# The split of W2 moved to ScalarE's tables and VectorE's lists, and the expert choice cut 96 and 32 graphs

## The chip, the cores and the metric

The kernel runs on one core of a Trainium2 chip. The core has TensorE (PE, matrix products), VectorE (DVE), ScalarE (ACT), GpSimd (POOL) and SyncE (SP), each with a queue of its own that runs in order; they wait for each other through semaphores. The metric is the device time of one execution, in microseconds. The kernel before takes 685.44 us (median of 3 runs, 685.24 to 685.61).

## The reference, cut to what matters

```python
x = x + relu((adj * d_row * d_col) @ (layernorm(x) @ gnn_W.T + gnn_b))    # 128 graphs of 128 nodes, 128 features
xt = layernorm(x).reshape(16384, 128)
probs = softmax(xt @ Wr + br)                  # 8 experts
top_p, top_idx = top_k(probs, 2); weights = top_p / top_p.sum()
xn = layernorm(xt)                             # per expert: xn * ln_g + ln_b
h = gelu(xe @ W1 + b1)                         # 128 -> 512, exact gelu
y = h @ W2 + b2                                # 512 -> 128
out = x + sum over the 2 chosen experts of weights * y
```

All inputs and outputs are float32.

## The kernel before

**Stage one, the graphs.** The 128 graphs are taken in 32 units of 4. A software pipeline (`steps`) lets every engine run a part of several units in one step: DVE takes statistics and degrees, POOL raises them to the power -1/2 and adds the graph term to x (L577, L584), ACT scales and copies, PE multiplies, SP loads and stores. The last steps hold only the later parts of the last units.

**The weights.** Each expert's W1, with the layernorm gain folded in by `products` on PE, and W2 are held in `wts` as two float16 halves: a high half (the rounded value) and a low half (what is left). Four pieces of code make them. ACT's `halves(k)` writes the high half of W2 of expert k+1 (L810) and scales `w2_f` in place (L812); it also copies the high half of W1 of expert k-1 out of PSUM (L815). POOL's loop behind its steps (L592 to L595) writes the low halves of W2. DVE's `low_of_w1` (L1159 to L1162) writes the low halves of W1, which also frees the PSUM bank that `products` of a later expert waits for: product 4 waits for three of them, product 5 for four.

**The routing.** `top_two(half, part)` finds the two best experts of half of the graphs in 5 parts (128 partitions x 64 graphs x 8 experts, so 512 elements in a row). The first half's parts run on DVE at the start of steps 33 to 37 of the pipeline, the second half's behind the steps, between the `low_of_w1` calls. Then come a one-hot table over 28 expert pairs (L1238), counts on PE (L970), their copy by ACT (L834), totals (L1246), and eight rounds of counting (L1289 to L1300, with L844 on ACT and L995 on PE) that give each token a slot in lists of 128 tokens. ACT writes wide constant tables for this: `iota_q` in pieces between its `halves`, then `graph_before` (L831), `iota_lo` and `iota_ge` (L836, L837).

**Stage two, the lists.** 155 tiles of 128 tokens with two experts each (27 of the tiles hold only part of the work). POOL gathers a tile's rows by an indirect DMA (L701), DVE normalises them (`normal_x`, L1414), PE transposes (L1036), ACT and DVE split the result into halves (L861, and `low_x`, L1352), PE multiplies with W1, ACT applies gelu twice (L870, L872), DVE takes the low half `hid_l` (L1434), PE multiplies with W2 two tiles later, and DVE combines. The numbers of the first six tiles come first (`numbers`, `tokens`), those of the others go through a transpose on PE and arrive in `rest_i` (L1430), for which POOL's seventh gather waits. The order of all queues is written out by hand.

Of the kernel before, what the change touches and what calls it, by code (L numbers as in the profile page):

```python
# [8 lines left out]
ALU = mybir.AluOpType  # L9
ACT = mybir.ActivationFunctionType  # L10
AX = mybir.AxisListType

P = 128
# [13 lines left out]
def ge(eng, sem, count, most=None):  # L27


    if isinstance(count, int) and most is not None:  # L30
        count = min(count, most)
    if not isinstance(count, int) or count > 0:
        eng.wait_ge(sem, count)
# [83 lines left out]
def gnn_moe(nc, x, adj, gnn_w, gnn_b, wr, br, ln_g, ln_b, w1, b1, w2, b2, out):  # L117
# [57 lines left out]
    def places_of(u):  # L175

        return len(experts_of(u))
# [21 lines left out]
    with ExitStack() as ctx:  # L199
# [261 lines left out]
        def _(pool):  # L461
# [127 lines left out]

            steps(pool, RING_A, UNITS, STAT2, step)  # L590

            for e in range(E):  # L592
                pool.wait_ge(w2s_ok, e + 1)
                pool.tensor_tensor(wts[:, e, W2L:W2L + H], w2_f[:, e, :], wts[:, e, W2H:W2H + H],
                                   ALU.subtract).then_inc(w2l_ok, 1)  # L595


            made = [0]

            def then(ins):  # L600
# [135 lines left out]
        def _(act):  # L736
# [32 lines left out]
            def step(t):  # L769
# [30 lines left out]
                    act.activation(x1T[:, r % 2], bank[3][:, :], ACT.Copy).then_inc(x1T_ok, 1)  # L800
                if isinstance(t.i, int) and t.unit(0)[0] == 2:
                    small_weights()
                if isinstance(t.i, int) and t.unit(0)[0] >= W_STEP - 1:
                    halves(t.unit(0)[0] - W_STEP)

            def halves(k):
                if 0 <= k + 1 < E:
                    if (k + 1) % (E // 2) == 0:
                        act.wait_ge(w2_ld[(k + 1) // (E // 2)], 16)
                    act.activation(wts[:, k + 1, W2H:W2H + H], w2_f[:, k + 1, :], ACT.Copy,  # L810
                                   scale=WSCALE).then_inc(w2h_ok, 1)
                    act.activation(w2_f[:, k + 1, :], w2_f[:, k + 1, :], ACT.Copy, scale=WSCALE).then_inc(w2s_ok, 1)  # L812
                if 0 <= k - 1 < E:
                    act.wait_ge(mix_ps, k)
                    act.activation(wts[:, k - 1, W1H:W1H + H], bank[W1_BANK[k - 1]], ACT.Copy).then_inc(w1h_ok, 1)  # L815
# [6 lines left out]
            for k in range(first, E):  # L822
# [13 lines left out]
            act.activation(iota_lo[:, :, :], low_no[:, :].unsqueeze(2).to_broadcast([P, P, WB]), ACT.Copy).then_inc(wide_ok, 1)  # L836
            act.activation(iota_ge[:, :, :], iota_hi[:, :].unsqueeze(2).to_broadcast([P, LISTS + 1, DVE_HI]),  # L837
                           ACT.Copy).then_inc(wide_ok, 1)
            act.wait_ge(slot_ok, 1)

            for n in range(ROUNDS):
# [38 lines left out]
        def _(pe):  # L880
# [119 lines left out]
                      stop=True).then_inc(tiles_ps, 1)  # L1000

            pe.wait_ge(w1l_ok, E)
            pe.wait_ge(w2l_ok, E)
            pe.wait_ge(b2_ok, 3)
            pe.wait_ge(table_ok, 1)

# [36 lines left out]
            for u in range(TILES + 2):  # L1043
# [21 lines left out]
                if u >= 2:  # L1065
                    v = u - 2
                    pe.wait_ge(hl_ok, v + 1)
                    ge(pe, res_ok, v - 1)
                    for n in range(places_of(v)):
                        o = bank[6 + v % 2][:, n * D:(n + 1) * D]  # L1070
                        mm(o, ones_2[:, :], weight(v, n, B2), True, False)
                        for j in range(HJ):
                            high = weight(v, n, W2H + j * P)
                            mm(o, hid_h[:, v % 3, n, j], high, False, False)
                            mm(o, hid_h[:, v % 3, n, j], weight(v, n, W2L + j * P), False, False)
                            last = mm(o, hid_l[:, v % 3, n, j], high, False, j == HJ - 1)
                    last.then_inc(y_ps, 1)

        @block.vector
        def _(dve):  # L1080
# [7 lines left out]
            def step(t):  # L1088
# [67 lines left out]
                if isinstance(t.i, int) and t.unit(0)[0] == 4:  # L1156
                    low_biases()

            def low_of_w1(e):  # L1159
                dve.wait_ge(w1h_ok, e + 1)  # L1160
                dve.tensor_tensor(wts[:, e, W1L:W1L + H], bank[W1_BANK[e]], wts[:, e, W1H:W1H + H],  # L1161
                                  ALU.subtract).then_inc(w1l_ok, 1)  # L1162
# [11 lines left out]
            def then(ins):  # L1174

                made[0] += 1
                ins.then_inc(link, 1)
                dve.wait_ge(link, made[0])
# [1 line left out]
            s = {n: t[:, :] for n, t in sm.items()}  # L1180

            def top_two(half, part):
                gs = slice(half * B // 2, (half + 1) * B // 2)
                lg, big, is_it, iota = logits[:, gs, :], wide[:, gs, :], mask[:, gs, :], iota_e[:, gs, :]
                per_e = lambda ap: ap[:, gs].unsqueeze(2).to_broadcast([P, B // 2, E])
                h = {n: t[:, gs] for n, t in sm.items()}
                if part == 0:
                    then(dve.tensor_tensor(lg, lg, br_all[:, :].unsqueeze(1).to_broadcast([P, B // 2, E]), ALU.add))
                if part == 1:
                    then(dve.tensor_reduce(h["m1"], lg, AX.X, ALU.max))  # L1190
                    then(dve.tensor_tensor(is_it, lg, per_e(sm["m1"]), ALU.is_equal))
# [12 lines left out]
            def first_half(k):  # L1204
                if k == 0:
                    dve.wait_ge(pool_ok, 2)
                    dve.wait_ge(lg_ok, UNITS // 2)
                top_two(0, k)

            steps(dve, RING_A, UNITS, SCALED, step)  # L1210
# [204 lines left out]
                                  tile_row[:, r, D:D + 1], ALU.subtract, ALU.mult).then_inc(xn_ok, 1)  # L1415

            numbers(slice(FIRST, LISTS))
            normal_x(0)
            normal_x(1)
            tokens(slice(FIRST, LISTS))  # L1420
            low_x(0)
            low_x(1)
            normal_x(2)
            normal_x(3)
            for u in range(TILES):
                k = places_of(u)
                z_u = banks[:, 2 * (u % 2):2 * (u % 2) + k, :].rearrange("p n (j t) -> p n j t", t=P)
# [10 lines left out]
                    normal_x(u + XN)  # L1438
                if is_gated(u):
                    gate(u)  # L1440
                if u >= 2:
                    combine(u - 2)
                if 0 <= u - at_extra[EXTRAS] - 3 < HEAD:
# [22 lines left out]
```

## Time and profile before

| what | value |
|---|---|
| median of 3 runs | 685.44 us |
| the profiled execution's own time | 685.41 us |
| its span, first to last instruction | 683.7 us |
| PE busy | 603.4 us (88%) |
| DVE busy | 570.6 us (83%) |
| ACT busy | 510.6 us (75%) |
| POOL busy | 505.2 us (74%) |
| mean granted TensorE clock | 0.947 |

The profiled execution is the source of every single duration; its time is 1.7 us longer than its span, and is the median of the runs to within 0.03 us. The trace can be read as a timeline (start, duration, engine, line, operation, and in brackets how long the engine stood idle before and what released it), as busy time per stretch, or as the chain of work that ended last. In the chain, stage two is almost only PE from 251 us on; the stretch of about 163 to 245 us is almost only DVE.

### The profile page before, as it was taken

The numbers are of one execution on the slowest core, as the hardware profiler recorded it, in microseconds if no ns is written. First come the engines' busy times: TensorE is split into PE (matmuls) and PEld (weight loads), VectorE is DVE, ScalarE is ACT, GpSimd is POOL, SyncE is SP. The second block draws the span as 40 slices with busy tenths as digits, with TensorE's granted clock in tenths as the row PEclk, the third lists the DMA queues.
The fourth block names the chain that finished last, engine by engine and source line by source line (L and its number), as shares of the span: only waits on it lengthen the run. The fifth ranks groups of instructions, "written<-read, shape, count | busy, mean of one in ns | idle before, by whom it ended". The sixth has DMA issues, their size and how long they took to land.

```text
span 683.7 us, 23992 instructions
## 1 busy us (share of the span) xinstructions
PE 603.4 (88%) x8611; PEld 565.7 (83%) x8611; DVE 570.6 (83%) x1925; ACT 510.6 (75%) x952; POOL 505.2 (74%) x509
## 2 busy tenths in 40 slices
PE   3688878778775569999999999999999999999994
PEld 2577778777214469999999999999999999999994
DVE  6699998887999958888888888888888888888874
ACT  3988888888748647777777777777777777777772
POOL 8999989888759454677767776777767767776773
PEclk9999999999755579999999999999999999999998
DMA  6255555577039111111111111111111111111110
GB/s 192 71 157 177 158 180 183 154 229 230 5 8 15 3 33 34 43 46 51 48 44 47 50 49 43 49 46 50 46 46 51 46 44 48 50 46 42 50 54 29
DMA packets 54428, 50.35 MB, mean 74 GB/s; under 512 B 23010, under 2 KB 39538, under 8 KB 54324
## 3 DMA queue, kind: packets, MB, share of 16 engines
q1 hardware_dynamic: 44624, 29.76, 19.9%
q0 software_dynamic: 9056, 19.04, 10.1%
q8 instruction: 70, 1.15, 0.7%
q14 instruction: 34, 0.28, 0.1%
q10 hardware_dynamic: 644, 0.12, 0.1%
HBM read 31.73 MB, written 17.17 MB: 72 GB/s over the span
## 4 chain that ended last, share of the span: by engine, by line
PE 72%; DVE 12%; ACT 6%; issue 5%; POOL 3%; DMA 1%; ACTq 0%; POOLq 0%; DVEq 0%
PE banks L1029 59%; ACT xd L775 6%; PE banks L914 5%; PE banks L922 4%; PE banks L1036 3%; PE banks L930 2%; DVE lo_hot L1289 1%; DVE lo_hot L1295 1%; POOL y L577 1%; DVE wts L1161 1%; DMA gnn_b_col<-in_gnn_b 1%; DVE hi_ge L1291 1%; DVE r_slot L1271 1%; DMA tile_row<-token_rows,list_i 0%; DVE stats L1115 0%
## 5 line engine op out<-in xcount | busy, mean ns | idle before, releaser
L1434 DVE TENSOR_TENSOR hid_l<-banks,hid_h 128x1024 f16<-128x1024 f32 (+1 forms) x155 | 178.4, 1151 | 63.8 <-ACT banks L872 63.6
L870 ACT ACTIVATE hid_h<-banks 128x1024 f16<-128x1024 f32 (+1 forms) x155 | 149.8, 966 | 99.0 <-PE banks L1029 99.0
L1029 PE MATMUL banks<-xh,wts 128*128 128x128 f16 x2312 | 221.1, 220 | 1.9 <-DVE xl L1352 1.9
L1029 PE MATMUL banks<-wts,hid_h 128*128 x2312 | 220.7, 219 | 0.0
L1029 PE MATMUL banks<-wts,hid_l 128*128 (+1 forms) x1156 | 209.4, 219 | 0.1
L1029 PE MATMUL banks<-xl,wts 128*128 128x128 f16 x1156 | 203.4, 220 | 0.0
L701 POOL DMA_INDIRECT tile_row<-token_rows,rest_i x149 | 154.4, 1036 | 49.5 <-issue 40.0
L1029 PEld LDWEIGHTS banks<-xh,wts 128*128 x2312 | 184.3, 98 | 3.3 <-DVE xl L1352 2.6
L1029 PEld LDWEIGHTS banks<-wts,hid_h 128*128 128x128 f16 x2312 | 177.8, 98 | 3.0
L707 POOL DMA_INDIRECT out<-result,rest_i x122 | 123.8, 1014 | 71.9 <-DVE result L1396 52.6
L872 ACT ACTIVATE banks<-banks 128x1024 f32<-128x1024 f32 (+1 forms) x155 | 147.3, 950 | 4.9
L1029 PEld LDWEIGHTS banks<-wts,hid_l 128*128 128x128 f16 x1156 | 113.0, 98 | 2.4 <-issue 1.4
L1029 PEld LDWEIGHTS banks<-xl,wts 128*128 (+1 forms) x1156 | 113.8, 98 | 0.1
L577 POOL TENSOR_TENSOR y<-z,neg_half 128x16 f32<-128x16 f32 (+1 forms) x37 | 97.5, 2634 | 15.2 <-DVE z L1133 12.2
L914 PE MATMUL banks<-adjT,xd 128*128 128x128 f32 x256 | 39.5, 301 | 31.5 <-ACT xd L775 31.5
L914 PEld LDWEIGHTS banks<-adjT,xd 128*128 128x128 f32 x256 | 33.4, 204 | 37.6 <-ACT xd L775 37.6
L1029 PE MATMUL banks<-wts,ones 128*128 (+1 forms) x289 | 63.3, 219 | 1.2 <-DVE result L1396 1.2
L1414 DVE TENSOR_SCALAR xn<-tile_row 128x127 f32<-128x127 f32 x155 | 52.8, 341 | 2.6 <-DMA tile_row<-token_rows,list_i 2.1
L775 ACT ACTIVATE xd<-x_in,nms,xs 128x128 f32<-128x128 f32 x128 | 52.4, 483 | 0.9 <-DVE nms L1154 0.9
L1036 PE MATMUL banks<-ident,xn 128*128 128x128 f32 x155 | 43.9, 283 | 6.9 <-DVE xn L1414 6.9
L861 ACT ACTIVATE xh<-banks 128x128 f16<-128x128 f32 x155 | 42.2, 272 | 6.8 <-PE banks L1036 6.8
L1352 DVE TENSOR_TENSOR xl<-banks,xh 128x128 f16<-128x128 f32 x155 | 43.3, 280 | 0.0
(265 smaller groups left out, 994.8 us busy)
## 6 DMA issues: line engine op xcount, KB each, us to landing
x_in<-in_x SPq DMA_DIRECT2D x32, 256.0 KB, 2.7
adj_in<-in_adj SPq DMA_DIRECT2D x32, 256.0 KB, 3.1
token_rows<-x SPq DMA_DIRECT2D x32, 256.0 KB, 3.8
tile_row<-token_rows,rest_i POOLq DMA_INDIRECT x149
w_f<-in_w SPq DMA_DIRECT2D x2, 1024.0 KB, 8.5
out<-result,rest_i POOLq DMA_INDIRECT x122, 2.3
token_rows<-scales SPq DMA_DIRECT2D x1, 384.0 KB, 28.5
tile_row<-token_rows,list_i POOLq DMA_INDIRECT x6
```

The costliest lines, as they stand in the source:

```text
L577: pool.tensor_tensor(y[:, r % 2, cols], z[:, r % 2, cols], neg_half[:, cols], ALU.pow).then_inc(y_ok, 1)
L701: pool.indirect_dma_start(tile_row[:, r, :], None, rows[:, :], bass.IndirectOffsetOnAxis(ap=list_at_hand(u), axis=0), bounds_check=last_to ...
L707: pool.indirect_dma_start(out_rows, bass.IndirectOffsetOnAxis(ap=list_at_hand(u), axis=0), row, None, bounds_check=last_token, oob_is_err= ...
L775: last = act.activation(xd[:, r % 2, c], x_in[:, r, c], ACT.Identity, bias=nms[:, r % 2, c:c + 1], scale=xs[:, r % 2, c:c + 1])
L870: act.activation(hid_h[:, u % 3, 0:k], z, ACT.Gelu, scale=1.0 / WSCALE).then_inc(hh_ok, 1)
L872: act.activation(z, z, ACT.Gelu, scale=1.0 / WSCALE).then_inc(hid_ok, 1)
L914: last = pe.matmul(bank[2][:, c * P:(c + 1) * P], xd[:, r % 2, c], adjT[:, r % 3, c * P:(c + 1) * P], start=True, stop=True)
L1029: last = pe.matmul(out, stationary, moving, start=start, stop=stop)
L1036: pe.transpose(bank[4 + u % 2][:, 0:P], xn[:, u % XN], ident[:, :]).then_inc(xT_ps, 1)
L1352: dve.tensor_tensor(xl[:, u % 3], bank[4 + u % 2][:, 0:P], xh[:, u % 3], ALU.subtract).then_inc(xl_ok, 1)
L1414: dve.tensor_scalar(xn[:, u % XN, 0:D - 1], tile_row[:, r, 0:D - 1], tile_row[:, r, D + 1:D + 2], tile_row[:, r, D:D + 1], ALU.subtract, A ...
L1434: dve.tensor_tensor(hid_l[:, u % 3, 0:k], z_u, hid_h[:, u % 3, 0:k], ALU.subtract).then_inc(hl_ok, 1)
```

## The change

W2's high halves are written by ACT in one run of eight behind `iota_ge`, ahead of its wait for `slot_ok`; the in-place scaling of `w2_f` and the semaphore for it are gone. The low halves are written by DVE, by a new `low_of_w2(e)`, in eight calls spread over the head of the lists; POOL's loop is gone. PE waits for them ahead of the first product with W2, not ahead of the lists. `low_x(0)` and `low_x(1)` move ahead of `tokens` of the remaining lists. `top_two` takes 96 graphs in its first run and 32 in its second.

```diff
@@ POOL
-            for e in range(E):
-                pool.wait_ge(w2s_ok, e + 1)
-                pool.tensor_tensor(wts[:, e, W2L:W2L + H], w2_f[:, e, :], wts[:, e, W2H:W2H + H],
-                                   ALU.subtract).then_inc(w2l_ok, 1)
@@ ACT
-                if isinstance(t.i, int) and t.unit(0)[0] >= W_STEP - 1:
+                if isinstance(t.i, int) and t.unit(0)[0] >= W_STEP:
                     halves(t.unit(0)[0] - W_STEP)
             def halves(k):
-                if 0 <= k + 1 < E:
-                    if (k + 1) % (E // 2) == 0:
-                        act.wait_ge(w2_ld[(k + 1) // (E // 2)], 16)
-                    act.activation(wts[:, k + 1, W2H:W2H + H], w2_f[:, k + 1, :], ACT.Copy,
-                                   scale=WSCALE).then_inc(w2h_ok, 1)
-                    act.activation(w2_f[:, k + 1, :], w2_f[:, k + 1, :], ACT.Copy, scale=WSCALE).then_inc(w2s_ok, 1)
                 if 0 <= k - 1 < E:
...
+            for k in range(E):
+                if k % (E // 2) == 0:
+                    act.wait_ge(w2_ld[k // (E // 2)], 16)
+                act.activation(wts[:, k, W2H:W2H + H], w2_f[:, k, :], ACT.Copy, scale=WSCALE).then_inc(w2h_ok, 1)
             act.wait_ge(slot_ok, 1)
@@ PE
-            pe.wait_ge(w2l_ok, E)
...
                     ge(pe, res_ok, v - 1)
+                    if v == 0:
+                        pe.wait_ge(w2l_ok, E)
@@ DVE
+            def low_of_w2(e):
+                dve.wait_ge(w2h_ok, e + 1)
+                dve.scalar_tensor_tensor(wts[:, e, W2L:W2L + H], w2_f[:, e, :], WSCALE, wts[:, e, W2H:W2H + H], ALU.mult,
+                                         ALU.subtract).then_inc(w2l_ok, 1)
...
             def top_two(half, part):
-                gs = slice(half * B // 2, (half + 1) * B // 2)
+                gs = slice(half * B * 3 // 4, B * 3 // 4 + half * B // 4)
+                graphs = gs.stop - gs.start
...
-                    dve.wait_ge(lg_ok, UNITS // 2)
+                    dve.wait_ge(lg_ok, UNITS * 3 // 4)
...
             numbers(slice(FIRST, LISTS))
+            low_of_w2(0)
             normal_x(0)
+            low_of_w2(1)
+            low_of_w2(2)
+            low_x(0)
             normal_x(1)
+            low_of_w2(3)
+            low_x(1)
             tokens(slice(FIRST, LISTS))
-            low_x(0)
-            low_x(1)
             normal_x(2)
             normal_x(3)
+            low_of_w2(4)
+            low_of_w2(5)
...
                     gate(u)
+                if u == 0:
+                    low_of_w2(6)
+                    low_of_w2(7)
```

What this makes of the queues, at the places that the prediction speaks of. First DVE behind the last step of stage one, before: L1161 is a low half of W1 (`wts<-banks`), the others are parts of `top_two` on the second half.

```order
L1161 TENSOR_TENSOR wts<-banks,wts 128x512 x2
L1188 TENSOR_TENSOR logits<-logits,br_all 128x512
L1161 TENSOR_TENSOR wts<-banks,wts 128x512
L1190 TENSOR_REDUCE r_m<-logits 128x64
L1191 TENSOR_TENSOR mask<-logits,r_m 128x512
L1161 TENSOR_TENSOR wts<-banks,wts 128x512
```

The same place in the changed kernel, where the low half of W1 is L1159:

```order
L1159 TENSOR_TENSOR wts<-banks,wts 128x512 x2
L1187 TENSOR_TENSOR logits<-logits,br_all 128x256
L1159 TENSOR_TENSOR wts<-banks,wts 128x512
L1189 TENSOR_REDUCE r_m<-logits 128x32
L1190 TENSOR_TENSOR mask<-logits,r_m 128x256
L1159 TENSOR_TENSOR wts<-banks,wts 128x512
```

The order there is unchanged; the parts of `top_two` are half as long, and those of the first run, in the steps ahead, are 768 elements instead of 512.

Then ACT behind its last unit, before: L810 and L812 are the high half of W2 and its scaling, L815 a high half of W1, L825 a piece of `iota_q`.

```order
L815 ACTIVATE wts<-banks 128x512
L825 ACTIVATE iota_q<-pair_no 128x640
L810 ACTIVATE wts<-w_f 128x512
L812 ACTIVATE w_f<-w_f 128x512
L815 ACTIVATE wts<-banks 128x512
L825 ACTIVATE iota_q<-pair_no 128x640
```

And ACT in the changed kernel from its last high half of W1 (L803) to the first Sign (L836); L830 are the high halves of W2:

```order
L803 ACTIVATE wts<-banks 128x512
L818 ACTIVATE r_e<-r_t 128x128
L819 ACTIVATE graph_before<-later 128x3584
L822 ACTIVATE counts<-banks 128x28
L824 ACTIVATE iota_lo<-low_no 128x2048
L825 ACTIVATE iota_ge<-iota_hi 128x774
L830 ACTIVATE wts<-w_f 128x512 x8
L836 ACTIVATE hi_step<-iota_hi,r_step_bias 128x129 x80
```

Sixteen instructions have left the first place, and eight stand in the second.

Last, DVE at the head of the lists, before: the third `numbers` instruction (L1336), `normal_x` (L1414), `tokens` (L1340), `low_x` (L1352), the first `hid_l` (L1434), and `rest_i` (L1430).

```order
L1336 SCALAR_TENSOR_TENSOR slots<-slots,onehot 128x8x122
L1414 TENSOR_SCALAR xn<-tile_row 128x127 x2
L1340 TENSOR_REDUCE list_f<-slots 128x122
L1352 TENSOR_TENSOR xl<-banks,xh 128x128 x2
L1414 TENSOR_SCALAR xn<-tile_row 128x127 x2
L1434 TENSOR_TENSOR hid_l<-banks,hid_h 128x1024
L1352 TENSOR_TENSOR xl<-banks,xh 128x128
L1414 TENSOR_SCALAR xn<-tile_row 128x127
L1362 SCALAR_TENSOR_TENSOR gates<-tile_row,list_pair 128x1 x2
L1430 TENSOR_SCALAR rest_i<-banks 128x149
```

In the changed kernel, from the instruction behind `numbers` to the first `hid_l`; L1154 is `low_of_w2`, L1413 `normal_x`, L1351 `low_x`, L1339 `tokens`. Two further L1154 stand between the first `gates` and `rest_i`.

```order
L1154 SCALAR_TENSOR_TENSOR wts<-w_f,wts 128x512
L1413 TENSOR_SCALAR xn<-tile_row 128x127
L1154 SCALAR_TENSOR_TENSOR wts<-w_f,wts 128x512 x2
L1351 TENSOR_TENSOR xl<-banks,xh 128x128
L1413 TENSOR_SCALAR xn<-tile_row 128x127
L1154 SCALAR_TENSOR_TENSOR wts<-w_f,wts 128x512
L1351 TENSOR_TENSOR xl<-banks,xh 128x128
L1339 TENSOR_REDUCE list_f<-slots 128x122
L1413 TENSOR_SCALAR xn<-tile_row 128x127 x2
L1154 SCALAR_TENSOR_TENSOR wts<-w_f,wts 128x512 x2
L1439 TENSOR_TENSOR hid_l<-banks,hid_h 128x1024
```

The two `low_x` now stand in front of `tokens`, each behind one to three instructions for W2.

## Rows read from the trace of the kernel before

**Rows 1.** Head of the page: the span.

```profile
span 683.7 us, 23992 instructions
```

**Rows 2.** Busy us in one stretch: PE, PEld, DVE, ACT, POOL, then clock, DMA share, GB/s.

```profile
320.00:660.00 340.00, 339.86 (x5888) 334.91 (x5886) 287.16 (x722) 259.43 (x371) 245.41 (x248) 1.00 0.17 48
```

**Rows 3.** DVE timeline, steps 33 to 37: start, us, what, [idle before, releaser].

```profile
158.26 0.68 DVE L1188 TENSOR_TENSOR logits<-logits,br_all 128x512 f32<-128x512 f32 x1
160.55 0.19 DVE L1104 TENSOR_TENSOR logits<-banks,scales 128x32 f32<-128x32 f32 x1 [0.71 <-DVE stats L1097]
165.24 0.19 DVE L1104 TENSOR_TENSOR logits<-banks,scales 128x32 f32<-128x32 f32 x1 [1.50 <-issue]
174.09 0.42 DVE L1201 TENSOR_TENSOR mask<-mask,iota_e 128x512 bf16<-128x512 bf16 x1
175.58 1.12 DVE L1147 COPY scales<-y 128x8 f32<-128x8 f32 x1
```

**Rows 4.** DVE timeline behind the steps.

```profile
178.18 1.27 DVE L1188 TENSOR_TENSOR logits<-logits,br_all 128x512 f32<-128x512 f32 x1
...
184.78 1.35 DVE L1196 TENSOR_TENSOR mask<-r_i,iota_e 128x512 bf16<-128x512 f32 x1
...
192.44 2.02 DVE L1238 TENSOR_TENSOR onehot<-iota_q,q_h 128x3584 f16<-128x3584 f16 x1
...
195.50 1.22 DVE L1161 TENSOR_TENSOR wts<-banks,wts 128x512 f16<-128x512 f32 x2
196.64 0.18 DVE L1246 COPY totals<-banks 128x28 f32<-128x28 f32 x1
```

**Rows 5.** POOL timeline: the last power of the steps, and the low halves of W2.

```profile
173.40 2.15 POOL L577 TENSOR_TENSOR y<-z,neg_half 128x8 f32<-128x8 f32 x1 [1.78 <-DVE z L1128]
175.52 10.07 POOL L594 TENSOR_TENSOR wts<-w_f,wts 128x512 f16<-128x512 f32 x8
```

**Rows 6.** PE timeline: products 4 and 5, and the start of product 6.

```profile
180.32 1.21 PE L948 MATMUL banks<-w_f,mix 128*128 128x512 f32 x2 [2.71 <-DVE wts L1161]
...
182.91 2.07 PE L948 MATMUL banks<-w_f,mix 128*128 128x512 f32 x2 [0.84 <-DVE wts L1161]
...
185.44 2.07 PE L948 MATMUL banks<-w_f,mix 128*128 128x512 f32 x2
```

**Rows 7.** ACT timeline: a high half of W2, the wide tables, the first Signs.

```profile
168.37 0.62 ACT L810 ACTIVATE wts<-w_f 128x512 f16<-128x512 f32 x1
...
191.32 3.18 ACT L831 ACTIVATE graph_before<-later 128x3584 f16<-128x3584 f16 x1
195.53 0.19 ACT L834 ACTIVATE counts<-banks 128x28 f16<-128x28 f32 x1 [1.02 <-PE banks L970]
...
208.22 23.60 ACT L844 ACTIVATE hi_step<-iota_hi,r_step_bias 128x129 f16<-128x129 f16 x80 [9.97 <-DVE r_step_bias L1282]
```

**Rows 8.** All engines at the head of the lists.

```profile
239.00 1.17 DVE L1336 SCALAR_TENSOR_TENSOR slots<-slots,onehot 128x976 f32<-128x976 f32 x1
239.29 1.77 POOL L701 DMA_INDIRECT tile_row<-token_rows,list_i  x1 [0.30 <-issue]
...
241.37 1.00 POOL L701 DMA_INDIRECT tile_row<-token_rows,list_i  x1 [0.30 <-issue]
...
242.72 0.35 DVE L1414 TENSOR_SCALAR xn<-tile_row 128x127 f32<-128x127 f32 x1 [1.63 <-DMA tile_row<-token_rows,list_i]
242.98 1.79 DVE L1340 TENSOR_REDUCE list_f<-slots 128x122 f32<-128x976 f32 x1
```

**Rows 9.** The chain of waits at the first product of the lists: start, us, what.

```profile
245.03 2.76 PE banks L1029 x24
```

**Rows 10.** DVE timeline, the first two tiles.

```profile
249.90 1.23 DVE L1434 TENSOR_TENSOR hid_l<-banks,hid_h 128x1024 f16<-128x1024 f32 x1 [4.23 <-ACT banks L872]
...
251.75 0.31 DVE L1430 TENSOR_SCALAR rest_i<-banks 128x149 int32<-128x149 f32 x1
```

**Rows 11.** PE timeline: the first product of the fourth tile.

```profile
254.31 0.22 PE L1029 MATMUL banks<-xh,wts 128*128 128x128 f16 x1
```

More of the change, by code:

```diff
@@ L1182, in top_two @@
             def top_two(half, part):
-                gs = slice(half * B // 2, (half + 1) * B // 2)
+                gs = slice(half * B * 3 // 4, B * 3 // 4 + half * B // 4)
+                graphs = gs.stop - gs.start
                 lg, big, is_it, iota = logits[:, gs, :], wide[:, gs, :], mask[:, gs, :], iota_e[:, gs, :]
-                per_e = lambda ap: ap[:, gs].unsqueeze(2).to_broadcast([P, B // 2, E])
+                per_e = lambda ap: ap[:, gs].unsqueeze(2).to_broadcast([P, graphs, E])
                 h = {n: t[:, gs] for n, t in sm.items()}
                 if part == 0:
-                    then(dve.tensor_tensor(lg, lg, br_all[:, :].unsqueeze(1).to_broadcast([P, B // 2, E]), ALU.add))
+                    then(dve.tensor_tensor(lg, lg, br_all[:, :].unsqueeze(1).to_broadcast([P, graphs, E]), ALU.add))
                 if part == 1:
```

## The prediction, made before the changed kernel was run

> **What bounds the kernel now.** I read the head of the page for the span: 683.7 us [rows 1]; the profiled execution took 685.41 us, 1.7 us more, and that is the median of the runs (685.44) within 0.03 us. So the sum below is made on the profiled execution. Then busy time by stretch: from 320 to 660 us PE is busy 339.86 of 340 us at full clock, while DVE has 287 and ACT 259 [rows 2]. The change takes nothing from PE's products there, so this stretch only moves as a block. The gain or loss must come ahead of it. From the last steps of stage one on, the chain of waits runs along DVE, and PE's products there slow from 1.21 to 2.07 us [rows 6], full clock to half. At the head of the lists the chain enters PE at 245.03 us [rows 9], and DVE leads up to it. Last I read the timelines of DVE, POOL, PE and ACT for 158 to 256 us [rows 3 to 8, 10, 11]: whatever reaches `totals` (196.64 us, [rows 4]) earlier moves all the routing behind it, and whatever starts the first product earlier than 245.03 moves the lists.
>
> **Sizes.** Two float32 operations with two inputs in SBUF, 0.68 us for 512 elements [rows 3] and 1.17 us for 976 [rows 8], give (1.17 - 0.68) / 464 = 1.06 ns an element: 256 elements more or less are 0.27 us. The all-bf16 product takes 0.42 us for 512 [rows 3]; for 256 of these I take 0.13 (bounds 0 and 0.27). A run of `top_two` has nine operations of the first kind and two of the second: 9 x 0.27 + 2 x 0.13 = 2.7 us that leave the second run and enter the first.
>
> **The first run, 96 graphs.** Its logits are there: step 33 has those of 26 units behind it, and 24 are asked for. By parts it adds 0.27, 0.53, 0.40, 0.80 and 0.67. The first two lie ahead of two stretches in which DVE waits for logits from PE anyway, 0.71 and 1.50 us [rows 3], and cost nothing; without that cover they would cost 0.8. The other three, 1.87 us, are on DVE's path. DVE before reached the last scale copy (L1147, 175.58) some 0.1 us early and waited for POOL's power (173.40 to 175.55, [rows 5]). Now the power comes 1.2 later, at 176.75, and DVE later still, at 177.3: +1.75.
>
> **POOL's loop goes.** It runs from 175.52 to 185.59, 8 operations with two SBUF inputs each [rows 5]. While it runs, DVE operations of the 0.68 kind take 1.27 and 1.35 [rows 4], the first and the last of three; these lose 0.6 and 0.7, and with the third and a bf16 product between I count 2.1 us; L1147, begun 0.06 us behind the loop's start, takes 1.12 us [rows 3] where a small copy takes 0.18 [rows 4]. With the loop gone L1147 gives back 0.95: the low halves of W1 start 1.75 - 0.95 = 0.8 us later than before. From there DVE gains 2.7 by the shorter run and 2.1 by the free port, so it alone would reach `onehot` (192.44, [rows 4]) 4.0 us earlier.
>
> **What is late next.** Product 4 on PE waits for the third low half of W1. Between the start of the low halves and that one only L1188 gets shorter (1.27 to 0.41), against the 0.8 lost: it starts within 0.1 us of 180.32 [rows 6]. It takes until 182.0, and product 5, which before waited until 182.91 for DVE, follows at once: 0.9 us earlier. From product 5 on each takes 2.53 us (182.91 to 185.44, [rows 6]) at the low level of the clock, so the last one, ACT's copy of it, the Exp and `graph_before` are 0.9 to 1.0 earlier and no more. DVE waits some 0.5 us for PE's products 4 and 5, so `onehot` starts at about 189.0 and the counts are there at about 192.1; but ACT is in `graph_before` until 194.50 - 0.95 = 193.55. The copy of the counts then starts at 193.55 instead of 195.53 [rows 7]. Before, DVE came out of the last low halves of W1 only for `totals` at 196.64, 1.1 us behind the start of that copy; now it stands ready, and 0.6 for copy, product and two handovers gives 194.15: 2.5 us earlier. PE's next products, which began only just after `totals`' own product, come 2.2 to 2.4 earlier. I take 2.4. Bounds: 3.4, if DVE alone sets it (189.0 + 4.2), and 0.8, if all five longer parts of the first run are on the path.
>
> **ACT.** Sixteen operations, one every 0.52 us [rows 7], leave a stretch in which ACT mostly waits for PE; they bring nothing beyond the above. Eight come back behind `iota_ge`: 8 x 0.52 = 4.2 us. What is queued behind them is the first Sign, before which ACT idles 9.97 us [rows 7]. Cost nothing; without that cover 4.2.
>
> **From `totals` to the lists** all runs on DVE's results: rounds, POOL's order of lists, the store of the scales shift together. Nothing.
>
> **The head of the lists.** The operation of `low_of_w2` is not in the trace. Nearest rows: 0.61 us each for W1's low half of the same size (two in 1.22, [rows 4]), 0.68 with two SBUF inputs [rows 3], 1.35 beside a POOL operation [rows 4]. I take 0.65, nearest to the first two: eight are 5.2 us. DVE has idle time here: 1.63 us before the second `normal_x` [rows 8] and 4.23 before the first `hid_l` [rows 10], 5.9 in all. In times of before: W2's first ends at 240.8, `normal_x(0)` follows 0.2 late, two more end at 242.5, `low_x(0)` at 242.7, and `normal_x(1)` starts at 242.8 as its row lands (242.72, [rows 8]). The 1.79 us of `tokens` no longer stand ahead of `low_x(0)`. PE turns the second tile (0.3 us) and starts the first product at 243.5 instead of 245.03 [rows 9]: 1.5 us. The fourth W2 hides while ACT makes xh; `tokens` ends at 246.0 to 246.2, when PE's 2.76 us product [rows 9] ends; the fifth and sixth hide behind ACT's gelus, the first `hid_l` is 1.5 earlier. The seventh and eighth, 1.3 us, do not hide: `rest_i` (251.75, [rows 10]) and the second `hid_l` stay within 0.3 of their old times, and PE waits 0.4 for the eighth. The second `hid_l` starts at 252.0 at the latest, takes 1.15, and the fourth tile's `low_x` behind it 0.25, so PE starts that tile at 253.4 against 254.31 [rows 11]; from there it runs without a gap. Left over: 0.9. Bounds: gain 1.4, loss 1.1 (next part). POOL's seventh gather has 9 tiles in hand; `rest_i` at the old time costs nothing.
>
> **Sum.** 685.41 - 2.4 - 0.9 = 682.1 us.
>
> **The gather's port, a rival from the trace.** The second gather took 1.77 us, the third 1.00 [rows 8]; during 0.88 us of the second DVE ran an operation with two SBUF inputs. Three of W2's low halves now follow that one. If the gather is held by each, its row lands 3 x 0.65 = 1.95 us later, the first product starts 0.3 later than before, `tokens`, `rest_i` and the last W2 are pushed, and PE's third tile is 1.1 late: 685.41 - 2.4 + 1.1 = 684.1. Against it: POOL seems to get its turn between two DVE operations, as there was a gap behind L1336 and it needed only 0.9 from there.
> The Trainium skill (SBUF — State Buffer, Who interferes with whom) says that VectorE with two SBUF inputs and a GpSimd operation that reads SBUF exclude each other for a whole instruction. By that rule, with the gather reading its offsets, the time would be up to the 684.1 above; rows 4 agree for POOL's tensor operations (1.27 against 0.68), no row decides it for gathers.
>
> **Other rivals.** (a) PE's products are not the limit: the clock stays up through product 5, or PE gets in earlier. Then DVE sets `totals` at 193.2, 3.4 earlier: 681.1. For it: only 0.8 us lie between the two paths. Against: the clock had fallen by 182.91 [rows 6] with PE as active as it will be. (b) The longer first run costs all of its 2.7 us, as its parts delay logits and powers. Low halves of W1 start 1.7 later, product 5 hardly earlier, `totals` 0.8 earlier: 683.7. Against: the two idle stretches. (c) Slower: each W2 low half takes 1.35 us, as DVE's operations did beside POOL's loop; POOL gathers there, the second and third of six at 239.29 and 241.37 [rows 8]. 8 x 1.35 = 10.8 us against 5.9 idle leave 4.9 on the path, less 2.4: 687.9. It decides from (5.9 + 2.4) / 8 = 1.04 us each. Against: L1336 took its full-speed 1.17 beside a gather [rows 8].
>
> **How the numbers follow.** Forecast 0.52; gather held 0.22; (a) 0.12; (b) 0.08; (c) 0.06. A measurement of this kernel tells 0.2%, 1.37 us, from no change, so faster ends at 684.07. Forecast, (a), (b) and half of the held gather, whose 684.1 is its full price, lie below, less a little for mishaps: faster 0.84, same 0.10, slower 0.06. The range 680.9 to 684.2 takes in (a), (b) and the held gather, and leaves out (c) and the edges.
>
> **What would show it.** Right: L1147's last copy at 0.2 us; the shorter `top_two` operations near 0.41; ACT's counts right behind `graph_before`; `totals` near 194.2; first product of the lists 3.9 us earlier than before, continuous PE 3.3 earlier. Wrong: a second gather over 2 us; W2 low halves over 1 us; DVE waiting for powers in step 37; a wait of PE for the eighth low half over 1 us.

## The result, and the profile after

The changed kernel takes 681.20 us (median of 4 runs, 680.72 to 681.58) against 685.53 us (median of 4, 685.24 to 685.75) for the kernel before: 4.3 us less, ratio 0.9936, 95% interval 0.9921 to 0.9951. The forecast was 682.1 within 680.9 to 684.2. Its profiled execution took 680.72 us over a span of 679.0, 4.7 us less than the one before; the readings below are made on that pair.

VectorE's timeline of the changed kernel, from the last scale copy to `totals` (start, duration, what, idle time ahead and its releaser in brackets). These rows answer to [rows 3, 4].

```profile
177.23 0.16 DVE L1140 COPY scales<-y 128x8 f32<-128x8 f32 x1
...
178.87 0.42 DVE L1187 TENSOR_TENSOR logits<-logits,br_all 128x256 f32<-128x256 f32 x1
...
182.99 0.69 DVE L1159 TENSOR_TENSOR wts<-banks,wts 128x512 f16<-128x512 f32 x1 [0.82 <-ACT wts L803]
...
189.16 2.03 DVE L1237 TENSOR_TENSOR onehot<-iota_q,q_h 128x3584 f16<-128x3584 f16 x1
...
193.37 0.18 DVE L1245 COPY totals<-banks 128x28 f32<-128x28 f32 x1
...
233.21 0.17 DVE L1343 TENSOR_SCALAR list_i<-list_f 128x6 int32<-128x6 f32 x1
```

The copy begins 1.65 us later than before and takes 0.16 instead of 1.12. `onehot` is 3.28 us earlier, `totals` 3.27, and `list_i`, the numbers of the first six lists, 3.30 (it stood at 236.51). So the routing moved as one block. The 0.82 us is DVE waiting for ACT's copy of the product of expert 4.

TensorE and ScalarE beside it, which answer to [rows 6, 7]: the products of experts 4 to 7, and ACT from the copy of product 5 on.

```profile
180.16 1.56 PE L940 MATMUL banks<-w_f,mix 128*128 128x512 f32 x2 [2.30 <-DVE wts L1159]
...
182.19 2.04 PE L940 MATMUL banks<-w_f,mix 128*128 128x512 f32 x2
...
184.48 1.13 PE L940 MATMUL banks<-w_f,mix 128*128 128x512 f32 x2
...
185.85 1.12 PE L940 MATMUL banks<-w_f,mix 128*128 128x512 f32 x2
```

```profile
184.59 0.60 ACT L803 ACTIVATE wts<-banks 128x512 f16<-128x512 f32 x1 [1.18 <-PE banks L941]
...
188.03 3.18 ACT L819 ACTIVATE graph_before<-later 128x3584 f16<-128x3584 f16 x1
192.26 0.19 ACT L822 ACTIVATE counts<-banks 128x28 f16<-128x28 f32 x1 [1.05 <-PE banks L962]
...
194.89 4.26 ACT L830 ACTIVATE wts<-w_f 128x512 f16<-128x512 f32 x8
204.91 23.58 ACT L836 ACTIVATE hi_step<-iota_hi,r_step_bias 128x129 f16<-128x129 f16 x80 [5.76 <-DVE r_step_bias L1281]
```

Product 5 is at the low level of the clock, products 6 and 7 are at the high one: 1.37 us from start to start, where the kernel before had 2.53. So `graph_before` is done at 191.2, and ACT waits 1.05 us before it copies the counts; it does not hold them. The eight high halves of W2 take 4.26 us out of the idle time before the Signs, which goes from 9.97 to 5.76.

The head of the lists: DVE first, then POOL's second and third gathers, then PE with its wait for the last low half of W2. These answer to [rows 8 to 11].

```profile
236.91 0.69 DVE L1154 SCALAR_TENSOR_TENSOR wts<-w_f,wts 128x512 f16<-128x512 f32 x1
...
237.77 1.28 DVE L1154 SCALAR_TENSOR_TENSOR wts<-w_f,wts 128x512 f16<-128x512 f32 x2
238.97 0.28 DVE L1351 TENSOR_TENSOR xl<-banks,xh 128x128 f16<-128x128 f32 x1
239.36 0.35 DVE L1413 TENSOR_SCALAR xn<-tile_row 128x127 f32<-128x127 f32 x1
...
246.78 1.29 DVE L1154 SCALAR_TENSOR_TENSOR wts<-w_f,wts 128x512 f16<-128x512 f32 x2
247.99 0.31 DVE L1435 TENSOR_SCALAR rest_i<-banks 128x149 int32<-128x149 f32 x1
...
235.99 1.76 POOL L695 DMA_INDIRECT tile_row<-token_rows,list_i  x1 [0.30 <-issue]
238.06 1.25 POOL L695 DMA_INDIRECT tile_row<-token_rows,list_i  x1 [0.31 <-issue]
...
240.03 0.31 PE L1020 MATMUL banks<-xh,wts 128*128 128x128 f16 x1
...
248.22 0.22 PE L1020 MATMUL banks<-wts,ones 128*128 x1 [0.18 <-DVE wts L1154]
249.68 0.23 PE L1020 MATMUL banks<-xh,wts 128*128 128x128 f16 x1
```

A low half of W2 takes 0.64 us in a row of two, 0.69 alone. The second `normal_x` starts at 239.36, 3.36 before its old time, so its row was not late. The first product starts at 240.03 instead of 245.03, 5.0 us earlier; of these 3.3 are inherited, 1.7 are new. PE waits 0.18 us for the eighth low half, and the fourth tile begins at 249.68, 4.63 before its 254.31: some of the 1.7 has gone, 1.33 is left. From there to the end the shift stays within 0.1 us. As a measure of the head I use the time from `list_i` to PE's transpose of the sixth tile. The kernel before, then the changed kernel:

```profile
236.51 0.17 DVE L1344 TENSOR_SCALAR list_i<-list_f 128x6 int32<-128x6 f32 x1
255.65 0.28 PE L1036 MATMUL banks<-ident,xn 128*128 128x128 f32 x1
```

```profile
251.03 0.28 PE L1027 MATMUL banks<-ident,xn 128*128 128x128 f32 x1
```

That is 255.65 - 236.51 = 19.14 us before, 251.03 - 233.21 = 17.82 after, 1.32 less. 3.30 + 1.32 makes 4.62 of the 4.7. The measure repeats well: over all profiles of this document it is 17.82 to 17.89 us in the eight that have the changed kernel's head, and 19.13 to 19.24 in the three that have the old one, although the granted clock came back up 2.8 to 5.5 us behind the first product in the eight.

### The profile page after: what moved, and what is told of

Its sections match the earlier page's. It is cut to its first block, busy times and chain, and to the rows that moved or that the text cites. A ratio compares the mean times of both kernels' runs of the same rounds, so it can differ in the third digit from the quotient of the medians.

```text
span 679.0 us, 23985 instructions
## 1 busy us (share of the span) xinstructions
PE 600.3 (88%) x8611; PEld 564.8 (83%) x8611; DVE 572.3 (84%) x1933; ACT 507.2 (75%) x944; POOL 495.2 (73%) x501
## 4 chain that ended last, share of the span: by engine, by line
PE 72%; DVE 11%; ACT 6%; issue 5%; POOL 4%; DMA 1%; ACTq 0%; POOLq 0%; DVEq 0%
PE banks L1020 59%; ACT xd L769 5%; PE banks L906 4%; PE banks L914 3%; PE banks L1027 3%; PE banks L922 2%; DVE lo_hot L1288 1%; POOL y L577 1%; DVE lo_hot L1294 1%; DMA gnn_b_col<-in_gnn_b 1%; DVE hi_ge L1290 1%; DVE r_slot L1270 1%; DVE wts L1159 1%; DMA tile_row<-token_rows,list_i 0%; DVE stats L1108 0%
## 5 line engine op out<-in xcount | busy, mean ns | idle before, releaser
L1413 DVE TENSOR_SCALAR xn<-tile_row 128x127 f32<-128x127 f32 x155 | 53.2, 343 | 0.5 <-DMA tile_row<-token_rows,rest_i 0.3
L1351 DVE TENSOR_TENSOR xl<-banks,xh 128x128 f16<-128x128 f32 x155 | 43.5, 281 | 0.2 <-ACT xh L853 0.2
```

The source lines that it names most:

```text
L1351: dve.tensor_tensor(xl[:, u % 3], bank[4 + u % 2][:, 0:P], xh[:, u % 3], ALU.subtract).then_inc(xl_ok, 1)
L1413: dve.tensor_scalar(xn[:, u % XN, 0:D - 1], tile_row[:, r, 0:D - 1], tile_row[:, r, D + 1:D + 2], tile_row[:, r, D:D + 1], ALU.subtract, A ...
```

## The experiments

Each was timed beside the kernel before on the same chip, but for the last, which is one execution of the kernel before. The kernel before was at 685.36 us beside the changed kernel again, the cut alone, W2 alone and `low_x` late; at 685.57 beside `low_x` alone, the products that nobody reads and both together; at 685.23 beside the seventh low half of W2; and at 685.48 beside the others. It differs by up to 0.34 us from chip to chip, so a difference of that size between two experiments means nothing.

**The changed kernel again.** No edit.

> The changed kernel once more. What it tells: whether TensorE's granted clock comes back ahead of products 6 and 7 (it fell at 180.8 us and was back at 184.0 in the first profile) in a second execution. If that return belongs to the kernel: clock 0.5 from about 181 to 184 us, full until 190, totals at 193.2 to 193.6, time 680.8 to 681.6. If it was the luck of one execution: products 5, 6 and 7 at 2.53 us each, graph_before ends at 193.6 or later, totals near 194.3, the profiled time some 0.9 us longer.

Measured: 681.29 us, ratio 0.9936 (0.9922 to 0.9949). The clock was different. PE's products 4 to 7 there:

```profile
179.91 2.05 PE L940 MATMUL banks<-w_f,mix 128*128 128x512 f32 x2 [2.30 <-DVE wts L1159]
182.43 2.07 PE L940 MATMUL banks<-w_f,mix 128*128 128x512 f32 x2
184.97 1.65 PE L940 MATMUL banks<-w_f,mix 128*128 128x512 f32 x2
186.87 1.12 PE L940 MATMUL banks<-w_f,mix 128*128 128x512 f32 x2
```

It had fallen before 180 and was back at 186, not 184. ACT was out of `graph_before` at 192.2 and still waited 0.48 us for the counts; DVE waited 1.30 and 0.21 us for the copies of products 4 and 5, `onehot` stood at 189.65, `totals` at 193.86. Neither expectation holds whole: the clock is not a property of the kernel, and `graph_before` was not the limit either. What a slower product costs reaches DVE through its waits for the fifth and sixth low half of W1.

**The cut alone.** The kernel before with this:

```diff
-                gs = slice(half * B // 2, (half + 1) * B // 2)
+                gs = slice(half * B * 3 // 4, B * 3 // 4 + half * B // 4)
...
-                    dve.wait_ge(lg_ok, UNITS // 2)
+                    dve.wait_ge(lg_ok, UNITS * 3 // 4)
```

> The kernel before with the expert choice cut 96 and 32 alone; W2's halves stay where they were. By my account the first run costs 1.75 us on DVE, the last scale copy still waits 0.9 us for POOL's loop, the second run gives back 2.7; product 4 starts 0.8 to 1.3 us later than in the kernel before, the products behind it are slow, and graph_before ends later: totals between 0.9 earlier and level, 684.6 to 685.6. If the cut were the source of the gain: 683 or less.

Measured: 684.11 us, ratio 0.9981 (0.9972 to 0.9990): 1.25 us, half a microsecond below my bounds. The profiled execution took 684.56, the longest of its eleven; it has the early end of what I gave for `totals`, 0.86 earlier:

```profile
177.29 0.92 DVE L1147 COPY scales<-y 128x8 f32<-128x8 f32 x1
...
181.78 1.32 DVE L1192 TENSOR_TENSOR mask<-logits,r_m 128x256 bf16<-128x256 f32 x1
...
185.49 0.42 DVE L1197 TENSOR_TENSOR mask<-r_i,iota_e 128x256 bf16<-128x256 f32 x1
...
191.58 2.02 DVE L1239 TENSOR_TENSOR onehot<-iota_q,q_h 128x3584 f16<-128x3584 f16 x1
...
195.78 0.18 DVE L1247 COPY totals<-banks 128x28 f32<-128x28 f32 x1
```

The third wide operation of the second run (L1197 here, 1.35 us before) is no longer lengthened by POOL's loop, seven of whose eight operations were over by then. Here the counts did follow right behind `graph_before` (their copy at 195.03), and `totals` still stood 4.20 us behind `onehot`, as in the kernel before.

**W2 alone.** The changed kernel with `top_two` on 64 and 64 graphs.

> The changed kernel with the expert choice cut 64 and 64 as before; W2's halves and low_x moved. By my account the copy gives back 0.95, the free port 2.1 and the head of the lists 1.3: DVE reaches onehot at about 189.4, totals 0.3 to 0.7 later than in the changed kernel, 681.5 to 682.0. If the cut carries a large part of the gain: 683 or more.

Measured: 681.37 us, ratio 0.9939 (0.9925 to 0.9953), 0.1 below my range and 0.1 above the changed kernel on the same chip, which the intervals cannot tell from nothing. Moving W2 and `low_x` carries the result; on top of it the cut brings nothing that can be measured. The profiles show where its gain goes: its `onehot` is at 189.31 and its DVE has no wait, while in the changed kernel the last scale copy starts 1.71 us later (177.23 against 175.52) and DVE waits 0.82, which leaves 0.15 of the 2.68 that the shorter second run saves. Product 4 came 1.4 us earlier, after only 1.18 us of idle PE, and in this profile the clock did not fall until 186.7:

```profile
178.73 1.10 PE L940 MATMUL banks<-w_f,mix 128*128 128x512 f32 x2 [1.18 <-DVE wts L1159]
...
183.43 1.13 PE L940 MATMUL banks<-w_f,mix 128*128 128x512 f32 x2
```

**The port alone.** The changed kernel with this ahead of POOL's routing work:

```diff
+            for half in range(2):
+                pool.wait_ge(w2_ld[half], 16)
+            for e in range(E):
+                pool.tensor_tensor(wts[:, e, W2L:W2L + H], w2_f[:, e, :], w2_f[:, (e + 1) % E, :], ALU.subtract)
```

> The changed kernel with a POOL loop put back in its old place: eight differences of W2 blocks, 512 elements each, written over by the later low halves. It adds no wait; what it costs is the port alone. Port theory: L1145's copy ahead of the low halves 0.9 us longer, each operation with two SBUF inputs in the second run held until a POOL operation ends, 0.4 to 0.9 us each for three or four of them; totals 2 to 3 us later, 683.2 to 684.2. Rival, the waits for PE and ACT would have hidden it: 681.2 to 681.8.

Measured: 684.03 us, ratio 0.9978 (0.9969 to 0.9987): 2.7 to 2.8 us over the changed kernel. POOL's eight, and DVE beside them:

```profile
176.82 10.22 POOL L595 TENSOR_TENSOR wts<-w_f 128x512 f16<-128x512 f32 x8
...
177.08 1.03 DVE L1145 COPY scales<-y 128x8 f32<-128x8 f32 x1
...
179.58 1.22 DVE L1192 TENSOR_TENSOR logits<-logits,br_all 128x256 f32<-128x256 f32 x1
180.83 0.69 DVE L1164 TENSOR_TENSOR wts<-banks,wts 128x512 f16<-128x512 f32 x1
181.44 0.41 DVE L1194 TENSOR_REDUCE r_m<-logits 128x32 f32<-128x256 f32 x1
181.88 1.54 DVE L1195 TENSOR_TENSOR mask<-logits,r_m 128x256 bf16<-128x256 f32 x1
...
196.63 0.18 DVE L1250 COPY totals<-banks 128x28 f32<-128x28 f32 x1
```

`totals` is back at its time of before (196.64). The operations with two inputs in SBUF grow from 0.42 to 1.22 and 1.54 us, the copy from 0.16 to 1.03; the reduction (one input) and the low half of W1 (one input in PSUM) keep 0.41 and 0.69. The Trainium skill (SBUF — State Buffer, Who interferes with whom) says that VectorE operations with two SBUF inputs contend with a GpSimd instruction that reads SBUF, that a copy can, and that a reduction never does. The trace agrees for the operations shown; of the two copies only the one of 8 elements was held, the one of 4 right behind it took 0.16. The whole loss is there at `totals`, and the head takes 17.89 us as without the loop. So the port is the largest part of the gain, 2.7 to 2.8 of 4.3 us.

**`low_x` late, and `low_x` alone.** The first is the changed kernel with the two calls back behind `tokens`:

```diff
             low_of_w2(2)
-            low_x(0)
             normal_x(1)
             low_of_w2(3)
-            low_x(1)
             tokens(slice(FIRST, LISTS))
+            low_x(0)
+            low_x(1)
```

> The changed kernel with low_x(0) and low_x(1) behind tokens of the remaining lists, as before. My account: the first product of the lists starts about 2.3 us later, and most of it stays: 683.0 to 683.6, so the W2 low halves alone cost the head about 1 us and the reordering wins it back twice. Rival: the wait is hidden behind ACT's gelus and DVE's W2 low halves, which then run ahead: 681.2 to 681.8.

Measured: 682.98 us, ratio 0.9958 (0.9944 to 0.9972), 1.7 over the changed kernel on the same chip. The head takes 253.13 - 233.00 = 20.13 us, 1.0 more than before. DVE and PE:

```profile
241.82 0.48 DVE L1351 TENSOR_TENSOR xl<-banks,xh 128x128 f16<-128x128 f32 x2
242.16 0.29 PE L1020 MATMUL banks<-xh,wts 128*128 128x128 f16 x1 [2.03 <-DVE xl L1351]
...
247.03 1.23 DVE L1439 TENSOR_TENSOR hid_l<-banks,hid_h 128x1024 f16<-128x1024 f32 x1 [3.02 <-ACT banks L864]
...
253.13 0.29 PE L1027 MATMUL banks<-ident,xn 128*128 128x128 f32 x1
```

PE waits 2.03 us for the first `low_x`, where the changed kernel has no wait at that place, and only then is DVE idle, 3 us before the first `hid_l`: the low halves stand in front of what PE waits for, and the idle time behind it hides nothing. The head's 2.31 us over the changed kernel come from this one profile, of the longest execution (683.29); the five lie between 681.89 and 683.29, and their median has 1.7.

The second is the kernel before with `low_x(0)` behind `normal_x(0)` and `low_x(1)` behind `normal_x(1)`, ahead of `tokens`.

> The kernel before with low_x(0) and low_x(1) ahead of tokens and nothing else. From the kernel with low_x late: the head pays 1.0 us for the W2 low halves and the reordering gives 2.3 back. So here the full 1.7 to 2.3 us of the reordering: 683.1 to 683.7. Rival: without the W2 low halves the reordering is worth only the time that tokens held the first split, less what PE's transpose of list_f then waits for tokens: 684.0 to 684.6.

Measured: 684.03 us, ratio 0.9975 (0.9965 to 0.9985). The rival's numbers, not mine, by its sixth transpose:

```profile
253.97 0.28 PE L1036 MATMUL banks<-ident,xn 128*128 128x128 f32 x1
```

The head takes 253.97 - 236.41 = 17.56 us, 1.58 less than before. So in the profiles the price of W2's low halves depends on the order: 1.0 us with `tokens` ahead of the splits (20.13 against 19.14), 0.26 with `tokens` behind them (17.82 against 17.56). Early splits are worth 1.6 without the low halves and 2.3 with them. The medians have the same sign but not the same size, 1.5 and 1.7, a difference inside their spread.

**A gap between products 4 and 5.**

```diff
-                ge(pe, w1l_ok, W1_FREED[e])
+                ge(pe, w1l_ok, 5 if e == 5 else W1_FREED[e])
```

> The changed kernel with one wait more: product 5 on PE waits for the fifth low half of W1, which leaves PE idle for about 1.5 us between products 4 and 5. If the clock comes back only behind unbroken work, as in the changed kernel, products 5 to 7 run at 2.53 us each, graph_before ends at 195 us or later, totals 2 to 2.6 us later: 683.2 to 683.8. If the clock comes back at about 184 us anyway: products 6 and 7 at 1.37 us, graph_before ends by 192.3, DVE's wait for the sixth low half makes totals 0.5 to 0.8 later: 681.7 to 682.0.

Measured: 681.75 us (681.39 to 682.82), ratio 0.9948 (0.9935 to 0.9962). Product 5 started at 183.53, the clock came back at 187.3, product 6 took a mixed 1.96, product 7 1.37; `onehot` stood at 190.76, `totals` at 194.96. The median is within the second expectation, the return of the clock is between the two, and the profiled execution (682.47) cost more than the median. The experiment is inconclusive on what brings the clock back.

**Products that nobody reads.** Two products more on PE in its idle time ahead of product 4.

```diff
+                if e == 4:
+                    pe.wait_ge(relu_ok, UNITS)
+                    pe.matmul(bank[4], mix[:, 0, :], w1_f[:, 0, :], start=True, stop=True)
+                    pe.matmul(bank[4][:, 0:256], mix[:, 0, :], w1_f[:, 0, 0:256], start=True, stop=True)
```

> The changed kernel with two products more on PE, whose results nobody reads (512 and 256 columns, into a free bank), in its idle time ahead of product 4. They ask what the granted clock is worth here. If the clock holds the changed kernel: products 4 to 7 at 1.37 us each, DVE's wait for the fifth low half of W1 0.4 instead of 0.8 and none for the sixth, onehot 0.4 to 0.7 earlier, 680.6 to 680.9. If it does not (graph_before is not the limit and DVE's waits stay): 681.1 to 681.4.

Measured: 680.42 us, ratio 0.9922 (0.9910 to 0.9935), 0.2 below my range. In the profile the clock stays at its high level until 189.8, and PE and DVE show:

```profile
179.94 1.13 PE L944 MATMUL banks<-w_f,mix 128*128 128x512 f32 x2 [0.72 <-DVE wts L1163]
...
184.21 1.13 PE L944 MATMUL banks<-w_f,mix 128*128 128x512 f32 x2
...
188.25 2.03 DVE L1241 TENSOR_TENSOR onehot<-iota_q,q_h 128x3584 f16<-128x3584 f16 x1
```

From the last scale copy to `onehot` DVE needs 11.14 us; in the two profiles of the changed kernel it needed 11.93 and 12.66. So in these profiles the clock held the changed kernel by 0.8 to 1.5 us, in full through DVE's waits (0.82 us in one, 1.30 and 0.21 in the other, none here), about twice what I had given. The medians have 0.8.

**Low halves of W1 early.** The changed kernel with `low_of_w1(2)` and `low_of_w1(3)` directly behind the first two, ahead of `top_two(1, 0)`.

> The changed kernel with the third and fourth low halves of W1 ahead of the second run of the expert choice. Product 4 starts 0.4 us earlier, product 5 is free at once, the fifth low half (which DVE waited 0.82 us for) finds its input ready: onehot 0.8 us earlier, 680.3 to 680.6. Rival: the clock falls or returns at another place, graph_before becomes the limit again and nothing is gained: 681.0 to 681.6.

Measured: 679.77 us (679.58 to 681.06), ratio 0.9925 (0.9912 to 0.9939), 0.5 below my range and 1.4 to 1.5 below the changed kernel's two medians; two of its five runs took 680.8 and 681.1. PE and DVE:

```profile
179.46 1.16 PE L940 MATMUL banks<-w_f,mix 128*128 128x512 f32 x2 [1.84 <-DVE wts L1159]
181.09 2.07 PE L940 MATMUL banks<-w_f,mix 128*128 128x512 f32 x2
...
188.32 2.02 DVE L1237 TENSOR_TENSOR onehot<-iota_q,q_h 128x3584 f16<-128x3584 f16 x1
```

The clock fell here too and was back only at 187.2, but DVE's own work stands between the low halves and the waits are gone: 11.33 us from copy to `onehot`, 0.60 and 1.33 less than in the two profiles of the changed kernel.

**Both together.** The two idle-time products and the early low halves.

> Third and fourth low halves of W1 early, and the two idle-time products ahead of product 4. In the kernel with the early low halves alone the copy of the counts waited for graph_before (191.9 us) and totals was at 192.5. With the clock up, graph_before ends 1.5 us earlier or more, but DVE sets totals: gain over it 0 to 0.4, 679.4 to 679.8. If graph_before really was the limit: 679.0.

Measured: 680.14 us, ratio 0.9918 (0.9905 to 0.9931). `graph_before` ended 3.2 us earlier than in the kernel above, at 188.8, and `totals` 0.26, at 192.27, again 4.20 behind `onehot`. The median is 0.3 above the range that I gave, inside the spread of these runs: with DVE's waits gone the clock is worth nothing that these runs resolve.

**The seventh low half of W2 ahead.** The kernel with early low halves of W1, and `low_of_w2(6)` ahead of the loop over the tiles.

> The kernel with the early low halves of W1, and the seventh low half of W2 ahead of the first hid_l, where DVE idled 0.62 us, instead of behind it. If the two late low halves are what is left of the head's price (0.26 us against the kernel before with low_x moved alone): rest_i 0.6 earlier after list_i, PE's wait of 0.18 us for the eighth gone, the head 0.2 to 0.3 shorter, 679.5 to 679.7. If the first hid_l is pushed instead: the head unchanged or 0.1 longer, 679.8 to 680.0.

Measured: 679.72 us (679.58 to 680.09), ratio 0.9920 (0.9906 to 0.9933). PE no longer waits for the eighth, the head takes 249.84 - 232.45 = 17.39 us instead of 17.85. That is 0.46 less, more than expected; the time does not show it beyond its spread.

**The kernel before again**, one execution.

> The kernel before once more, one look. If the clock's stay at its low level through products 5 to 7 belongs to the kernel: products 5, 6 and 7 at 2.53 us each, clock 0.5 from 181.3 to 190 us, totals near 196.6. If it is luck: full clock from about 185 to 187 us on.

It took 685.83 us. The clock was already down at product 4 (2.04 us), products 5 to 7 began 2.54 us apart, and it came back at 189.5; `totals` was at 196.78. A third profile of the same instructions up to the lists is that of `low_x` alone: the clock was back at 187.1 and `totals` stood at 196.78 again. In the kernel before DVE never waited there for the products, so the level of the clock cost `totals` nothing.

## Why the prediction was right, and which step failed

**Right, with sizes.** The path was the forecast one up to `onehot`, through the port, the shorter run and DVE's wait for PE. The first run's first two parts hid, the other three cost: the copy began at 177.23 (said: 177.3) and took 0.16 (0.18). The shorter operations took 0.42 (0.41). Product 4 started at 180.16 (within 0.1 of 180.32, missed by 0.06), `onehot` at 189.16 (189.0). W2's high halves took 4.26 us (4.2) out of ACT's idle time and cost nothing. No low half of W2 was held (0.64 us in a row of two, 0.69 and 0.72 alone, against 0.65). The port gave DVE the 2.1 + 0.95 us of the forecast: the same operations take 2.13 and 0.94 less in the kernel with W2 alone. Putting the loop back cost 2.8.

**The step that failed** is the one under "What is late next": that `graph_before` would hold the counts until 193.55 and `totals` until 194.15. Measured: counts at 192.26, `totals` at 193.37, 4.21 us behind `onehot`, which is the outcome of rival (a), to which I gave 0.12, though not by its condition: product 5 ran at the low level of the clock and started at 182.19, not ahead of the 182.0 that I had said. The time landed on the rival's 681.1 all the same. I had put products 5 to 7 at 2.53 us each because the kernel before showed that. They depend on when the granted clock comes back, and two of them had it. In the second execution of the changed kernel product 5 and most of product 6 were slow, and still the counts waited for PE, by 0.48 us, and not for ACT. No profile of the changed kernel has all of them slow.

An estimate from the rows: had products 6 and 7 of that execution been as slow as in the kernel before (2.54 us to the next start and 2.64 from product 7 to its copy, instead of 1.90 and 1.48), `graph_before` would have ended 1.8 us later, at 194.0, and held the counts and `totals` until about 194.5. So the step rests on its premise, the clock low through product 7, and that premise was met in neither execution.

In all fourteen profiles, the one of before included, DVE reaches `totals` 4.2 us behind `onehot`, also where the counts came directly behind `graph_before`. The cost of slow products lies where I gave it only 0.5 us, in DVE's waits for the fifth and sixth low half: 0.82 us and nothing in one execution, 1.30 and 0.21 in the other. This term was forecast as 2.4 and measured 3.3. So two of the signs named for being right failed: the counts did not follow right behind `graph_before`, and `totals` stood at 193.4, not near 194.2.

**A term of the wrong size.** The head was forecast as 0.9 and brought 1.32. The first product gained 1.7 (said: 1.5), PE waited 0.18 for the eighth low half (0.4), and I had let the second `hid_l` start as late as 252.0, in times of before; it started at 251.51. Together the two terms make the first product 5.0 us earlier instead of 3.9, PE's unbroken work 4.6 instead of 3.3, and the profiled execution 680.72 instead of 682.1. The median, 681.20, is nearer to the forecast than the profiled execution that the sum was made for; that part is luck.

**The rivals.** The held gather did not come: the second took 1.76 us (1.77 before) with the first low half of W2 beside it, from 236.91 us on, and only the third, which nobody waited for, went from 1.00 to 1.25 beside two low halves. Rival (b) is out by the 0.44 and 0.96 us that DVE still waited for logits in steps 33 and 34 (0.71 and 1.50 before, less by just the two longer parts), and by a last copy that came 1.65 us later and not 2.7. Rival (c) needed 1.04 us for a low half, and it was 0.64. The chance of faster adds up to 0.83 from the prediction's own parts, before anything is taken off for mishaps, where it states 0.84.

**What stays open:** what brings TensorE's clock back, and so which part of the spread of a microsecond between executions is due to it. The cut's own worth beside the W2 move is below what these runs resolve. How much the order at the head changes the price of the low halves is shown by one profile on each side, not by the times.

## What to carry to other kernels

Before work is taken off an engine that seems idle enough, look for what its port does to the neighbour: eight GpSimd operations that nobody waited for cost this kernel 2.8 us through VectorE, most of what the change gained. Work moved into idle time is cheap only behind the instruction that the next engine waits for; in the profiles the same low halves cost 1.0 us or 0.26, depending on whether a 1.8 us reduction stood ahead of the splits. And where a bound rests on a clock read from one execution, work it out at both levels of the clock before choosing the likeliest case.

## What the runs showed of the hardware that was not expected

The level of TensorE's clock in one and the same stretch is not the kernel's own. With the same instructions up to product 4, the changed kernel had it fall at 180.7 us and back at 184.1 in one execution, at 179.2 and back at 186.1 in another; the kernel before had it down from 181.2 to beyond 190 in one, from 179.3 to 189.5 in another, and with only the two `low_x` moved from 180.3 to 187.1. In the two kernels with early low halves of W1, which are alike in this stretch, it fell at 180.4 in one profile and stayed up in the other. PE had been idle 1.18 and 1.83 us ahead of product 4 in the two profiles where the clock stayed up without idle-time products, and 1.84 to 3.97 in those where it fell. The Trainium skill (TensorE: Matmul & The Clock Gate, What's actually happening) says that the moment of the change shifts between runs of the same kernel. The profiles agree, by 2 us for the return in the changed kernel.

Beside GpSimd's loop a VectorE operation of 256 elements could take longer than one of 512: five of 256 took 1.00 to 1.54 us and three of 512 took 1.27 to 1.35, where alone they take 0.42 and 0.68. What the hold costs seems to go by the neighbour's operation, about 1.25 us here, and by where in it the other falls, and not by the length of its own; that was not tested with neighbours of another size.
